# Two row counts moved forward and a last chunk moved ahead in a two-layer graph network

### What does this kernel compute?

```python
h = maximum(layernorm(x), 0)                       # x: 6250 x 96
def conv(x, W_msg, W_edge, W_root, b):             # 200,000 edges, sorted by dst
    msg = x[src] @ W_msg + edge_attr @ W_edge      # edge_attr: 200000 x 32
    agg = segment_max(msg, dst, num_segments=6250)
    agg = where(isneginf(agg), 0, agg)
    return agg + x @ W_root + b
c1 = leaky_relu(conv(h,  W1_msg, W1_edge, W1_root, b1))
c2 = leaky_relu(conv(c1, W2_msg, W2_edge, W2_root, b2))
out = x + c2
```

### What was edited?

Two entries of `FIND_BEFORE` grow by one, so that ScalarE takes one count more ahead of the second `Square` and one more ahead of the second `Sqrt`; the groups of counts behind the node pairs, 3, 3 and 1 before, become 3 and 2. In the middle node stage the last chunk's h is formed before the splits of the two chunks ahead of it, and its transposes, its y product and the copies of both come before the root product and root copy of the chunk ahead.

```diff
-FIND_BEFORE = (13, 4, 1, 2, 2)
+FIND_BEFORE = (13, 5, 1, 2, 3)
...
@@ ScalarE, node_copies, stages after the first
                         copy_y(c)
-                    copy_root(last - 1)
                     copy_hT(last)
                     copy_y(last)
+                    copy_root(last - 1)
                     copy_root(last)
...
@@ VectorE, update
-                    elif c:
+                    elif c == len(chunks) - 1:
+                        split_y(*chunks[c - 2])
+                        split_y(*chunks[c - 1])
+                    elif 0 < c < len(chunks) - 2:
                         split_y(*chunks[c - 1])
...
@@ TensorE, node_products, stages after the first
                         products(c, 0)
-                    products(last - 1, 1)
                     transposes(last)
                     products(last, 0)
+                    products(last - 1, 1)
                     products(last, 1)
```

### Where does the old version spend its time?

The page is one execution under the profiler, slowest core; times in us unless marked ns, Lnnn a source line. Parts: engine busy times, 40 slices in busy tenths (PEclk is TensorE's granted clock), DMA queues, the critical chain, the costliest instruction groups (busy, mean ns, idle before and its releaser), DMA issues. The chain is left out here.

```text
span 3543.1 us, 91567 instructions
## 1 busy us (share of the span) xinstructions
PE 3315.9 (94%) x24911; PEld 2622.4 (74%) x24911; DVE 3089.2 (87%) x5373; ACT 365.7 (10%) x803; POOL 2650.7 (75%) x2813
## 2 busy tenths in 40 slices
PE   5999999999999999999599999999999999999990
PEld 5777777777777777777477777777777777777770
DVE  9899998988998989899669998998989998898882
ACT  7200000000000000000220000000000000000000
POOL 6777777777777777777767777777777777777775
PEclk9999999999999999999679999999999999999995
DMA  6334333333433333333323333333333333333333
GB/s 203 114 110 115 109 115 112 112 112 112 112 112 112 112 112 112 112 112 113 116 78 111 115 112 112 112 112 112 112 112 112 112 112 112 112 112 112 112 113 105
DMA packets 193879, 402.51 MB, mean 114 GB/s; under 512 B 83583, under 2 KB 89407, under 8 KB 193567
## 3 DMA queue, kind: packets, MB, share of 16 engines
q0 software_dynamic: 90752, 146.13, 19.7%
q1 hardware_dynamic: 96158, 254.38, 19.6%
q10 hardware_dynamic: 6912, 1.34, 0.2%
HBM read 240.14 MB, written 161.46 MB: 113 GB/s over the span
## 5 line engine op out<-in xcount | busy, mean ns | idle before, releaser
L533 POOL DMA_INDIRECT ring<-y_table,meta_sb x2634 | 2496.7, 948 | 814.2 <-issue 801.8
L1162 PE MATMUL psum<-y_parts,search_space 128*128 128x288 bf16 x21952 | 2769.6, 287 | 4.5 <-DVE search_space L884 4.5
L1162 PEld LDWEIGHTS psum<-y_parts,search_space 128*128 128x128 bf16 x21952 | 2154.0, 98 | 531.0 <-DVE search_space L884 4.7
L884 DVE TENSOR_TENSOR search_space<-psum,tile_no 128x6272 bf16<-128x6272 bf16 x448 | 1530.6, 3417 | 1.9 <-ACT tile_no L774 1.9
L986 DVE SCALAR_TENSOR_TENSOR ring<-ring,cut 128x96 f32<-128x96 f32 x3135 | 992.9, 317 | 61.8
L961 DVE TENSOR_TENSOR ring<-ring,psum 128x288 f32<-128x288 f32 (+1 forms) x784 | 386.9, 493 | 253.6 <-DMA ring<-y_table,meta_sb 221.7
L1149 PE MATMUL psum<-w_edge_sb,ea 128*128 128x288 f32 (+1 forms) x1568 | 509.0, 442 | 7.6 <-DVE y_parts L872 6.5
L750 ACT COPY y_and_h<-psum 128x288 f32<-128x288 f32 x448 | 178.4, 398 | 2572.0 <-PE psum L1162 1477.7
L1149 PEld LDWEIGHTS psum<-w_edge_sb,ea 128*128 128x128 f32 x1568 | 268.3, 191 | 107.4 <-issue 8.0
L1158 PEld LDWEIGHTS psum<-w_edge_sb,ea 128*128 128x128 f32 x896 | 168.0, 191 | 114.7 <-ACT y_and_h L750 71.7
L968 DVE TENSOR_REDUCE ring<-y_and_h 128x96 f32<-128x288 f32 x448 | 213.6, 477 | 28.0 <-ACT y_and_h L750 28.0
(11 more groups left out here) (91 smaller groups left out, 323.4 us busy)
## 6 DMA issues: line engine op xcount, KB each, us to landing
maxima<-ring SPq DMA_DIRECT2D x112, 960.0 KB
ring<-y_table ACTq DMA_DIRECT2D x3456, 0.4 KB
ring<-y_table SPq DMA_DIRECT2D x3456, 0.4 KB
ea<-ea_t SPq DMA_DIRECT2D x114, 448.0 KB
maxima<-ring SPq DMA_DIRECT2D x112, 384.0 KB
ring<-y_table,meta_sb POOLq DMA_INDIRECT x2634
hot_sb<-hot_src SPq DMA_DIRECT2D x114, 256.0 KB
y_table<-y_and_h SPq DMA_DIRECT2D x18, 240.0 KB, 2.1
```

Source lines behind the costliest of these rows:

```text
L533: pool.indirect_dma_start(out=ring_step(slot, j), out_offset=None, in_=y_table[:, :], in_offset=bass.IndirectOffsetOnAxis(ap=meta_sb[:, ha ...
L884: nc.vector.tensor_tensor(wide[:, q, :, :], hot_ids(half).bitcast(bf16)[:, q * P:(q + 1) * P].unsqueeze(1).to_broadcast((P, NODE_TILES, P) ...
L1162: last = nc.tensor.matmul(hot_bank(half, q), wide[:, q, k, :], y_parts[:, k, :, :].rearrange("p s d -> p (s d)"), start=False, stop=k == N ...
```

### How fast was the old version?

| what | value |
|---|---|
| time, median of 3 | 3545.31 us (3545.31 to 3545.6) |
| profiled execution, its own time | 3544.89 us |
| span of its trace | 3543.1 us |
| TensorE matmul (PE) busy | 3315.9 us, 94% |
| VectorE (DVE) busy | 3089.2 us, 87% |
| GpSimd (POOL) busy | 2650.7 us, 75%, issuing not counted |
| ScalarE (ACT) busy | 365.7 us, 10% |
| mean granted TensorE clock | 0.970 of full speed |

### Faster or slower?

The kernel needs nearly the same time, 0.17% less.

The changed kernel takes 3539.13 us, median of 20 runs (3537.49 to 3541.88), against 3545.45 us for the kernel before, median of 20 (3543.45 to 3548.35). The ratio is 0.9983 with a 95% interval of 0.9978 to 0.9989: 6.3 us faster, between 3.9 and 7.8 us.

The account below looks back on a forecast made before the run. GpSimd's chain of 2,634 indirect edge gathers was taken to bound the kernel. Head 5.3 us, less 0.3 us for late stores, plus middle 0.6 us made 5.6 us: 3539.7 us, range 3538.6 to 3541.8 us.

Parts of the forecast that it names:

- The head's gain: Before layer 1's rounds: with two ScalarE counts moved earlier, GpSimd resumes near 42.3 us instead of 47.60; gain 5.3 us.
- The allowance: Ahead of layer 1's first edge gather: 0.3 us taken off the gain in case the last table store lands late.
- The middle's gain: Before layer 2's rounds: the last chunk's hT copy, y store and GpSimd's restart come earlier; gain 0.6 us.
- The way to slower: Head: unpaused row gathers delay table stores, three copy pairs wait 2.25 us more each, first edge gather 1.7 us later; 3546.4 us.
- The step that was too broad: After the head and middle: the summed 5.6 us gain lasts, since TensorE and VectorE have slack against the gathers.
- The sum: Whole kernel: 5.3 - 0.3 + 0.6 = 5.6 us faster, 3539.7 us, 0.16%; chance 0.90 of within 0.2%.

Follow-up runs that it names:

- second of two profiles of the changed kernel: The changed kernel unaltered, profiled again in a later timing beside the kernel before; its profiled execution took 3537.05 us.
- two comparisons: The changed kernel against the kernel before, timed twice: 3539.13 against 3545.45 us (ratio 0.9983), later 3538.20 against 3544.64 us (0.9982).

### Why the prediction came out

**The main cause.** GpSimd's chain of indirect gathers sets the time of this kernel, and the change lets it start sooner. Before, GpSimd stood idle for 5.98 us in the head for ScalarE's last row count; in the second of two profiles of the changed kernel that wait is 0.44 us, and the first edge gather of layer 1 comes at 61.56 us instead of 66.24, 4.68 us earlier. With the two counts moved and the middle stage left as it was the kernel took 3540.01 us against 3543.75. With four more gathers, about 5 us of GpSimd's own work, put ahead of the first edge gather of the changed kernel, it took 3542.91 us against 3538.20: 4.7 us of the 6.4 us of gain went back.

**What bounds the kernel.** The prediction read GpSimd as the bound although TensorE is 94% busy and GpSimd 75%. That held. In the profile of the kernel before, GpSimd's 2,634 edge gathers are busy for 2,496.7 us and the issue gaps of 0.30 us between them add 801.8 us, together 3,299 us of 3,543 us, and these gaps don't count as busy. In the Trainium skill, the page "Perfetto Trace Analysis", section "What "DMA-bound" means", lists the issuing engine's sequencer as one of the things a DMA-bound kernel can be bound on, and says that its slices are descriptor generation and not data movement; the trace agrees, with the DMA engines only 0.39 busy from 66 to 1700 us while GpSimd issues without a pause. When the changed kernel's ScalarE wrote the tile numbers twice, from which the one-hot matrices are built, TensorE's first product with such a matrix came at 73.97 us, 7.0 us later than in the kernel before; the kernel took 3541.51 us against 3543.75 for the kernel before, so TensorE's start by itself doesn't set the time.

**The head's gain.** Forecast: GpSimd resumes near 42.3 us and gains 5.3 us, less 0.3 us for table stores that may land late. Measured: it resumes at 42.48 us in the second profile of the changed kernel and at 42.49 us with the counts alone moved, and the first edge gather is 4.68 and 5.04 us earlier. The forecast of 5.0 us fits these two. The allowance was of the right size: the gap ahead of the first edge gather was 0.67 us instead of 0.30 in the one and 0.30 in the other. What the prediction didn't consider is that the head differs from one execution to the next. In the first profile of the changed kernel the first edge gather came only 3.27 us earlier. TensorE's granted clock was 0.79 of full speed from 32 to 40 us there, and GpSimd resumed 0.84 us later than in the second profile, at 43.32; from there to the first edge gather it took 19.65 us, where the second profile shows 18.71 us beside its 0.37 us of waiting, and why it took longer isn't shown.

**The middle's gain.** Forecast 0.6 us, since the last chunk's copies no longer wait behind the root product of the chunk ahead. From the last gather of a running maximum to GpSimd's first edge gather of layer 2, the eight profiles taken (one of the kernel before, two of the changed kernel, five of variants) show 12.33 us on average with the old order and 11.66 us with the new one: 0.67 us. With this part alone the kernel took 3543.10 us against 3543.75, which the times don't tell from nothing.

**The way to slower.** The prediction feared that row gathers without a pause would hold up the table stores by 2.25 us three times over. They hardly do: in the second profile of the changed kernel the last three copies of y waited 0.91, 0.74 and 1.26 us for stores, 2.91 us in all, where before it was 2.25 and 0.60 us, 2.85 us in all. The most in any profile with the counts moved is 4.69 us, in the kernel with the tile numbers written twice; its first edge gather waited 0.92 us beyond the issue gap.

**The step that was too broad** is that the gain lasts because TensorE and VectorE have slack against the gathers. For this change it held, but the slack is no reserve. At the first gather of the second half of the second edge round GpSimd needs four steps of VectorE's running maxima (its scans), which ended at 147.49 us before and at 147.63 us in the second profile after; the gather came at 155.20 and now comes at 150.40. When the tile numbers were written twice and VectorE started late, GpSimd waited 3.08 us at that very gather, which came 0.77 us behind the end of the scan, and the kernel was only 2.2 us faster than before. With that 0.77 us taken off, the slack shrank from 6.9 to 2.0 us.

**The sum.** Forecast 5.6 us, measured 6.3 and 6.4 us in two comparisons. What the traces place is 4.7 us in the head (second profile) and 0.67 us in the middle, 5.4 us, inside both intervals (3.9 to 7.8 us and 3.2 to 9.6 us). That the total fits is in part luck: measured one at a time, the counts gave 3.7 us (1.4 to 7.8) and the middle 0.65 us, 4.4 us together, so the times don't confirm the terms one by one. The last 1 us isn't placed. The profiles scatter by as much in stretches that the change doesn't touch: from the first to the last gather of the final maxima it took 63.48 us before, 63.42 us in the first profile of the changed kernel and 61.87 us in the second. From the first edge gather of layer 1 to the end of the trace, the three profiles with the old middle order took 3476.9 to 3477.4 us and the five with the new one 3473.7 to 3476.7 us. The 0.67 us of the middle is only a part of that difference, and whether the rest is more than scatter stays open.

### What carries over to other kernels?

An engine whose instructions are DMA issues can set the time at 75% busy: add its issue gaps and ask whether any of its idle time was ended by another engine; here that was one row of 5.98 us in a trace of 3.5 ms. Work that another engine does "somewhere" in a preamble should stand so that its last piece comes before the bottleneck asks for it, and moving two short counts by a few steps did that. After such a gain look again at who waits next: here about 2 us are left before VectorE's scans in the second round hold GpSimd up, and in one profile of the changed kernel the stores of the y table already delay its first edge gather by 0.37 us.

### What was not expected of the hardware?

TensorE's granted clock can fall in the middle of a busy head in one execution and not in the next of the same program. From 32 to 40 us it was 0.79 of full speed in one of eight profiles and 1.00 in the other seven; a value between the two levels, 1.2 and 2.4 GHz, means that part of the stretch ran at the lower one. TensorE had stood idle for 1.22 us shortly before, ahead of the products that start near 33 us, and for 0.47 to 1.11 us in the seven others. Whether that idle time is the reason isn't shown. GpSimd resumed about 0.8 us later there than in the other profile of the same program. And executions differ by 1 to 2 us in stretches whose instructions are the same (61.87 to 63.48 us for the final gathers of the maxima), so a gain of 0.6 us is seen in the trace's stretch and not in the medians.
